# A three-deep decoder-layer pipeline: PSUM banks given to several tenants in each step, and all engines' orders rewritten

## The edit

PSUM is declared as four pairs of banks, and each product is given a bank, or a pair, by the place that it has in the step; several kinds of product pass through each bank in one step. Features use three pairs in turn, scores three, numerators two banks, probability transposes four. The orders of the calls on all engines are rewritten for that. The second feature transpose, both numerators, three of five probability transposes and three of four value products of an item move to the next step. The two copies of the key-value matrix move from VectorE to ScalarE. Feature maxima and subtractions, rotary products, and the three layer norms change places on VectorE; the statistics and their aggregation are split. All context values are projected in the second step; the bias products move from the first step to the second. The next item's `xT` is loaded as soon as the value projection has read it. Buffers of stage D take other places in SBUF. No product and no elementwise operation of a full step is dropped. The core of the diff:

```diff
-        PX = pb("psum_features", 1024)
-        PA = pb("psum_a", 512)
-        PS = pb("psum_scores", 1024)
-        PT = pb("psum_probs_t", 512)
-        PB = pb("psum_b", 512)
-        PC = pb("psum_c", 512)
+        pairs = [pb(f"psum_{2 * n}{2 * n + 1}", 1024) for n in range(4)]
+        bank = lambda n: pairs[n // 2][:, 512 * (n % 2):512 * (n % 2 + 1)]
+        k_bank, q_bank, v_bank, n_bank, kv_bank = bank(4), bank(2), bank(5), bank(7), bank(4)
+        f_banks, ft_banks = (pairs[2], pairs[0], pairs[1], pairs[0]), pairs[3]
+        num_banks, oT_bank, wo_bank, x1T_bank = (bank(3), bank(0)), bank(4), bank(7), bank(3)
+        xq_bank, qT_bank, s_banks = bank(6), bank(7), (pairs[3], pairs[1], pairs[1], pairs[0])
+        p_banks, o_banks = (bank(6), bank(5), bank(7), bank(6), bank(3)), (bank(5), bank(6))
+        obT_bank, wx_bank, x2T_bank, h_bank, zT_bank, c_bank = bank(2), bank(4), bank(5), bank(5), bank(4), bank(2)
...
             def features(b, u):
-                if u > 0:
-                    after(pe, f_sub, 4, b, u)
+                if u < 2:
+                    after(pe, k_out, 2, b, 2)
                 else:
                     after(pe, q_out, 2, b, 2)
...
             def scores(b, u):
                 if u == 0:
                     after(pe, qT_out, 1, b, 1)
                     after(pe, ktbd_s, 1, b, 1)
-                    after(pe, s_sub, 4, b - 1, 4)
-                else:
-                    after(pe, s_sub, 4, b, u)
...
# TensorE, step(a, b, c): the order of a full step after the change (waits left out)
+                    kq_proj(a, k_bank, w["ak"], k_mm)
+                    features_T(b, 1)
+                    numerators(b, 0)
+                    numerators(b, 1)
+                    probs_T(c, 2)
+                    probs_T(c, 3)
+                    kq_proj(a, q_bank, w["aq"], q_mm)
+                    probs_T(c, 4)
+                    transpose_rows(oT_bank, oa).then_inc(oaT_mm, 1)
+                    weigh_values(c, 1)
+                    rows_times(wo_bank, oaT, w["ao"]).then_inc(wo_mm, 1)
+                    features(a, 0)
+                    weigh_values(c, 2)
+                    weigh_values(c, 3)
+                    norms(a)
+                    transpose_rows(obT_bank, ob).then_inc(obT_mm, 1)
+                    features(a, 1)
+                    transpose_rows(x1T_bank, x1).then_inc(x1T_mm, 1)
+                    rows_times(wx_bank, obT, w["xo"]).then_inc(wx_mm, 1)
+                    rows_times(xq_bank, x1T, w["xq"]).then_inc(xq_mm, 1)
+                    values(a)
+                    features(a, 2)
+                    features(a, 3)
...
+                            last = nc.tensor.transpose(qT_bank[:, d * T + t * P:d * T + (t + 1) * P],
...
+                    transpose_rows(x2T_bank, x2).then_inc(x2T_mm, 1)
+                    kv(a, 0)
+                    scores(b, 0)
+                    kv(a, 1)
+                    scores(b, 1)
...
+                        last = project(h_bank[:, r * T:(r + 1) * T], lambda d: w["s12"][:, d, r * FH:(r + 1) * FH],
...
+                    kv(a, 2)
+                    probs_T(b, 0)
+                    kv(a, 3)
+                    features_T(a, 0)
+                    scores(b, 2)
+                    probs_T(b, 1)
...
+                        last = nc.tensor.transpose(zT_bank[:, t * FH:(t + 1) * FH], z[:, t * P:(t + 1) * P], ident)
...
+                    scores(b, 3)
+                    weigh_values(b, 0)
...
+                        last = mm(c_bank[:, t * D:(t + 1) * D], z[:, t * P:(t + 1) * P], w3c_s[:])
...
# ScalarE: new there
+            def key_values(b):
+                after(act, kv_mm, 1, b, 1)
+                after(act, num_mm, 2, b - 1, 2)
...
+                    cp(kvbd[64 * s:64 * s + 64, :, s * DV:(s + 1) * DV],
+                       src[64 * s:64 * s + 64, :, s * DV:(s + 1) * DV]).then_inc(kv_out, 1)
...
# VectorE, end of a full step
+                    s_maximum(b, 0)
+                    s_subtract(b, 0)
+                    s_maximum(b, 1)
+                    f_maximum(a, 3)
+                    s_subtract(b, 1)
...
+                    f_subtract(a, 3)
...
+                    s_maximum(b, 3)
+                    aggregate(c, stz, mvz, stz_s, mvz_s)
+                    s_subtract(b, 3)
...
+                    norm_a(a, 0)
+                    norm_a(a, 1)
```

More of the change, by code:

```diff
@@ L327, in step @@
             def step(a, b, c):
+                more = a is not None and not (isinstance(a, int) and a == B - 1)
                 if b is not None:
@@ L332, in step @@
                     if isinstance(b, int) and b == 1:
-                        sp.wait_ge(pre_act, VALUE_EVENTS)
+                        sp.wait_ge(pre_act, B // 2)
                     place_values(b)
-                if a is not None and not (isinstance(a, int) and a == B - 1):
+                if more:
+                    after(sp, v_mm, 1, a, 1)
                     load_x(a + 1)
@@ L339, in step @@
                     sp.dma_start(x2_dram.rearrange("(b t p) d -> b p t d", b=B, p=P)[c], x2[:]).then_inc(x2_stored, 16)
+                if more:
+                    after(sp, xb_done, 1, a, 1)
+                    load_rows(a + 1)
+                if c is not None:
                     after(sp, y3_sum, TT, c, TT)
@@ L372, in project, with pre_keys @@
                 return last
[L374 to L378, removed]
+            def pre_keys(i):
+                n, c, hb = CT // 2, i // 2, i % 2
                 if i == 0:
@@ L381, in pre_keys @@
                     pe.wait_ge(L["kx"], 32)
-                if c == 1:
-                    pe.wait_ge(pre_dve, 2 * hb + 2 + 2)
+                    pe.wait_ge(L["cols"], 32)
+                    pe.wait_ge(n_out, 1)
+                else:
+                    pe.wait_ge(pre_dve, 2 + 2 * i)
                 for r, name in enumerate(("xk", "xkr")):
-                    last = project(banks[r][:, 0:n], lambda d: w[name][:, d, c * P:(c + 1) * P],
+                    last = project(pre_banks[r][:, 0:n], lambda d: w[name][:, d, c * P:(c + 1) * P],
@@ L412, in pre_bias @@
-                mm(PB[:, D:2 * D], ones[0:1, :], rows[:, 1, :], False, True).then_inc(pre_pe, 1)
-                pe.wait_ge(pre_pool, 5)
[L414 to L421, removed]
+                    mm(bias_bank[:, 0:D], cols[:, BV + c:BV + c + 1].to_broadcast([P, P]), w["xo"][:, c, :], c == 0, False)
@@ L422, in kq_proj @@
                 for c in range(DC):
-                    last = project(PX[:, 512 * which + c * T:512 * which + (c + 1) * T], lambda d: weights[:, d, c * P:(c + 1) * P],
+                    last = project(bank[:, c * T:(c + 1) * T], lambda d: weights[:, d, c * P:(c + 1) * P],
                                    lambda d: xT[:, d, :], DC)
@@ L547, in step @@
                 second = isinstance(a, int) and a == 1
[L549 to L555, removed]
+                third = isinstance(a, int) and a == 2
                 if A:
+                    if second or third:
+                        after(pe, kv_out, 2, b, 2)
+                    elif Cc:
+                        after(pe, stz_s, TT, c - 1, TT)
@@ new lines, in step @@
+                    numerators(b, 0)
+                    if Cc:
+                        after(pe, s_sub, 4, c, 4)
+                    else:
+                        after(pe, f_sub, 4, b, 4)
+                    numerators(b, 1)
+                if Cc:
+                    if not Bb:
+                        after(pe, s_sub, 4, c, 1)
+                    probs_T(c, 2)
+                    if not Bb:
+                        after(pe, pt_out, GROUPS, c, 1)
+                    probs_T(c, 3)
+                elif second:
+                    pre_values(0)
+                    pre_values(1)
@@ L563, in step @@
+                if A:
+                    if second:
+                        after(pe, f_sub, 4, b, 3)
+                    elif third:
+                        after(pe, s_sub, 4, c, 3)
+                    elif Cc:
+                        after(pe, y3_sum, TT, c - 1, TT)
                     if first:
                         pe.wait_ge(L["qkw"], 32)
-                    kq_proj(a, 1, w["aq"], q_mm)
-                if Cc and not A:
-                    weigh_values(c, 3)
+                    kq_proj(a, q_bank, w["aq"], q_mm)
@@ L568, in step @@
+                if Bb:
+                    after(pe, o_a, 2, b, 1)
+                if Cc:
+                    if not Bb:
+                        after(pe, s_sub, 4, c, 3)
+                    probs_T(c, 4)
+                elif second:
+                    pre_values(2)
                 if Bb:
                     after(pe, o_a, 2, b, 2)
-                    transpose_rows(PA, oa).then_inc(oaT_mm, 1)
-                if Cc and A:
-                    weigh_values(c, 3)
-                values_in_step_1(3, 4)
+                    if A:
+                        after(pe, k_out, 2, a, 2)
+                    else:
```

(199 more changed lines are left out.)

485 lines of the change are left out of this document (192 added, 293 removed).

## What the kernel has to compute

```python
# 1. random-feature attention (64 features a head)
Q, K, V = heads(x @ Wq.T) / 4, heads(x @ Wk.T) / 4, heads(x @ Wv.T)
def phi(y):
    xw = einsum('bhtd,hmd->bhtm', y, proj)
    return exp(xw - max(xw, -1)) * exp(-0.5 * sum(y * y, -1)) + 1e-6
KV, Ksum = phi(K)^T @ V, sum(phi(K), tokens)
x = layernorm(x + merge(phi(Q) @ KV / (phi(Q) @ Ksum)) @ Wo.T + bo)
# 2. cross-attention to the context: rotary q and k, softmax over 77 keys
x = layernorm(x + merge(softmax(rope(q) @ rope(k)^T / 4) @ v) @ Wo.T + bo)
# 3. gated feed-forward for all rows; 512 rows are gathered, sent to the best of 8 experts
#    and to the shared one, weighted by their scores, and scattered back
h = ln(silu(x @ sw1.T + sb1) * (x @ sw2.T + sb2)) * g + b
x = layernorm(x + final_out(h @ sw3.T + sb3, experts))
```

## Where the time went without the edit

| what | before |
|---|---|
| median of 3 runs | 501.96 us (499.34 to 505.02) |
| the profiled execution, its own time | 503.08 us |
| its span in the trace | 501.3 us |
| TensorE (PE) busy | 436.4 us, 87% |
| TensorE weight loads (PEld), which overlap PE | 339.0 us, 68% |
| VectorE (DVE) busy | 327.9 us, 65% |
| ScalarE (ACT) busy | 168.8 us, 34% |
| GpSimd (POOL) busy | 112.4 us, 22% |
| granted TensorE clock, mean | 0.954 |

### Its profile

The page is one execution under the profiler, slowest core; times in us unless marked ns, Lnnn a source line. Parts: engine busy times, 40 slices in busy tenths (PEclk is TensorE's granted clock), DMA queues, the critical chain, the costliest instruction groups (busy, mean ns, idle before and its releaser), DMA issues.

```text
span 501.3 us, 7939 instructions
## 1 busy us (share of the span) xinstructions
PE 436.4 (87%) x2594; PEld 339.0 (68%) x2594; DVE 327.9 (65%) x720; ACT 168.8 (34%) x248; POOL 112.4 (22%) x169
## 2 busy tenths in 40 slices
PE   5798979998998899889999988998978684799980
PEld 3676857986786688678778866976765362465650
DVE  0976387288758857875886687588665342276783
ACT  2132245425524531643544255334502321023210
POOL 2034010031023012201402030140143004414234
PEclk9988999999999999999999999999989887599986
DMA  8901010002012010101010120110010011311100
GB/s 293 321 1 44 6 42 1 2 6 65 14 34 67 2 42 5 64 0 43 13 55 21 25 65 0 42 27 0 21 26 23 1 43 47 97 56 32 42 0 22
DMA packets 26592, 21.45 MB, mean 43 GB/s; under 512 B 13442, under 2 KB 22154, under 8 KB 26443
## 3 DMA queue, kind: packets, MB, share of 16 engines
q1 hardware_dynamic: 25272, 18.36, 12.0%
q0 software_dynamic: 576, 1.31, 1.1%
q10 hardware_dynamic: 722, 1.52, 0.9%
HBM read 13.99 MB, written 6.82 MB: 42 GB/s over the span
## 4 chain that ended last, share of the span: by engine, by line
PE 40%; issue 10%; DVE 10%; ACT 6%; POOL 2%; DMA 1%; DVEq 0%; ACTq 0%; POOLq 0%
PE psum_a L366 9%; PE psum_features L366 5%; PE psum_b L366 5%; PE psum_c L366 4%; PE psum_features L1494 3%; DVE smax L888 2%; PE psum_scores L366 2%; PE psum_probs_t L527 2%; PE psum_scores L1494 2%; ACT phi L742 2%; ACT phi L745 2%; DVE pr L893 1%; DVE fmax L866 1%; PE psum_a L1520 1%; PE psum_b L1520 1%
## 5 line engine op out<-in xcount | busy, mean ns | idle before, releaser
L749 ACT ACTIVATE pr<-pr 128x616 f32<-128x616 f32 x32 | 22.9, 717 | 66.6 <-DVE pr L893 66.6
L366 PEld LDWEIGHTS psum_b<-vbd,prT 128*128 128x128 f32 x320 | 38.4, 191 | 9.2 <-ACT prT L723 5.7
L366 PE MATMUL psum_b<-vbd,prT 128*128 128x68 f32 (+1 forms) x320 | 41.0, 276 | 1.4 <-ACT prT L723 1.2
L888 DVE TENSOR_REDUCE smax<-psum_scores 128x8 f32<-128x616 f32 x32 | 25.6, 799 | 25.6 <-PE psum_scores L366 25.6
L866 DVE TENSOR_REDUCE fmax<-psum_features 128x16 f32<-128x1024 f32 x32 | 39.1, 1222 | 3.7 <-PE psum_features L366 3.4
L366 PE MATMUL psum_features<-projbd,qk 64*128 64x256 f32 x256 | 36.7, 406 | 4.5 <-DVE phi L879 3.0
L1112 POOL TENSOR_SCALAR rs<-mv 128x2 f32<-128x2 f32 x24 | 4.6, 193 | 158.2 <-issue 134.0
L879 DVE TENSOR_TENSOR phi<-psum_features,shift 128x1024 f32<-128x1024 f32 x32 | 39.2, 1224 | 1.1
L742 ACT ACTIVATE phi<-phi 128x1024 f32<-128x1024 f32 x32 | 33.7, 1053 | 14.2 <-DVE phi L879 14.0
L366 PE MATMUL psum_features<-xT,weights 128*128 128x256 f32 x128 | 33.3, 409 | 5.7 <-DMA weights<-in_w_aq 5.7
L366 PEld LDWEIGHTS psum_a<-va,phi 128*128 128x128 f32 x256 | 31.7, 191 | 8.5 <-issue 7.9
(11 more groups left out here) (210 smaller groups left out, 823.3 us busy)
## 6 DMA issues: line engine op xcount, KB each, us to landing
xT<-in_xT SPq DMA_DIRECT2D x8, 256.0 KB, 2.7
xrow<-in_x SPq DMA_DIRECT2D x8, 256.0 KB, 3.0
w<-in_w_units SPq DMA_DIRECT2D x8, 256.0 KB, 2.6
x_rows<-x SPq DMA_DIRECT2D x8, 256.0 KB, 2.9
y_rows<-y SPq DMA_DIRECT2D x8, 256.0 KB, 2.1
out<-x SPq DMA_DIRECT2D x8, 256.0 KB, 2.1
w_units<-in_w_units SPq DMA_DIRECT2D x1, 1024.0 KB
cst<-in_cst ACTq DMA_DIRECT2D x1, 845.0 KB, 7.9
```

What stands on the lines that cost most here:

```text
L366: return nc.tensor.matmul(o, l, r, start=start, stop=stop)
L749: nc.scalar.activation(pr[:, u, 0:HALF], pr[:, u, 0:HALF], ACT.Exp, scale=SCALE).then_inc(s_exp, 1)
L888: nc.vector.tensor_reduce(smax[:, u, :].rearrange("p (s j) -> p s j", s=2), banks(PS[:]), AX_X, ALU.max).then_inc(s_max, 1)
```

## Expected

TensorE's instruction order was taken to bound the third to eighth steps, with matmul time a floor. Wins of 12 us in six steps, 2 in the second, 2 draining and 1 opening make 17: 501.96 becomes 485 us, between 475 and 497.

## Measured

The edit saved 6.1% of the run time.

The kernel after takes 471.81 us (median of four runs, 471.17 to 472.24) against 502.89 us before in the same comparison: a ratio of 0.9388, 95% interval 0.933 to 0.9445. The profiled executions' spans are 501.3 and 470.5 us, so the traces have 30.8 us to explain.

A forecast was written before the change was run, and what follows sets the result against it.

The forecast's parts named there:

- What bounds a full step: TensorE's order: Third to eighth step: bound by TensorE's instruction order; a 44.90 us middle step has TensorE busy 42.23, VectorE 32.97.
- Matmul time is a floor: Middle step: TensorE's matmul time is untouched by the change; all it can win lies in the gaps, 2.4 us of waits.
- The win of a step: Five loop steps and the one before them: each wins about 2.0 of its 2.4 us of waits, 12 us together.
- Fillers win 2 us in the two draining stretches: Draining stretches, idle 8.8 and 11.0 us: more filler wins 2 us, while the last batch's chain stays serial.
- The opening and the second step win 3 us: Opening waits for loads and wins 1 us; the second step, 44.55 busy of 48, wins 2.
- The copies moved to ScalarE: Two key-value copies go from VectorE to ScalarE, busy only 18.68 of 44.90 us; no separate win stated.
- The thin margins: Second scores, first key-value product, x2 transpose: operands early by 0.1 to 0.5 us; failing by 3.5 in seven steps, about 510.

## Looking back

### Why the prediction was right in direction and too small

**The main cause.** A full step went from 44.90 to 41.17 us because TensorE no longer waits in it: the new order puts other work between a product and the result that it needs, and it can do so because a product no longer has to wait until the product before it has been read out of the same bank. All four waits listed in the old step were for operands (score exponentials, rotated queries, feature exponentials, copied probabilities), so what removes them is the new order: other work stands ahead of the product, or the operand comes earlier. That this order needs the free banks is shown: with the feature wait and the score waits alone put back on the new order, the step took 45.11 us and the kernel 503.04 us, as slow as before. The other side is shown only in part. With one feature product moved to banks of its own in the old kernel, the step stayed at 44.90 us, but nothing had waited there. With two products moved as fillers in the old kernel, the two waits that they filled, 0.85 and 0.89 us, came back as one of 1.7, and the step fell by 0.73 us to 44.17; the kernel took 507.56 us, since four other steps of its trace ran at a granted clock of 0.93. Scores with banks of their own in the old order, a more thorough order in the old banks, and VectorE's new order by itself were not tried.

The Trainium skill's page "Perfetto Trace Analysis", section "Matmuls", says that independent matmul groups should rotate through different PSUM banks so that the reading of one overlaps the next group's matmuls. The step of 45.11 us with the waits put back agrees; the unchanged 44.90 us, with one product moved in the old order, is a case in which one more bank pair was worth nothing.

**What bounds a full step: TensorE's order.** Right for the kernel before: with the new order, and the banks that it needs, the step fell by 3.73 us. After the change no wait of TensorE is listed in six steps, and 41.14 of 41.17 us are busy.

**"Matmul time is a floor", 42.23 us busy: this step failed.** The prediction took all of TensorE's listed busy time as untouchable and let the change win only part of the listed waits. The same matmuls are listed as busy for 41.14 us after the change, 1.09 less, and TensorE's idle time in a step went from 2.67 to 0.03 us; together that is 3.73. So listed busy time is not a floor: it depends on what stands behind a product. The profile models where a product ends, and the third feature product took 1.98 us from its start to the next one, of which 0.85 are listed as a wait, which leaves 1.13. The fourth took 1.26 us with no wait listed. With another kind of product right behind it a feature product took 1.06 us, in both kernels, and two back to back took 0.97 each. How much of the 1.09 us is hidden waiting and how much is the change from one kind of product to another was not separated. The win of a step was sized at 2.0 of 2.4 us of listed waits, and it was 3.73; in the five loop steps 19.15 us came instead of 10, in the step ahead of them 3.47 instead of 2.0. This is 10.6 of the 13.8 us by which I was short.

The same page of the Trainium skill, section "Identifying the Most-Contended Engine", calls the matmuls' busy share a poor measure of how near a kernel is to its limit, and points to the arithmetic done against the peak and to the share of weight loading instead. Here the busy share of 94% (42.23 of 44.90 us) left 2.67 us, and the step lost 3.73, which agrees. The share of weight loading rose from 78% (34.98 of 44.90) to 85% (35.07 of 41.17).

**Fillers win 2 us in the two draining stretches.** Wrong size, 5.48 us, and the mechanism is shown in part. The stretch up to the last score product fell from 37.43 to 32.32 us, with more matmuls in it; it had 8.9 us of listed waits and now has 2.4, and its granted clock rose from 0.91 to 1.00. The stretch behind it, the last item's serial chain, gave 0.4. About half of the gain comes from the score products that need not wait for one another: with the score waits put back, alone or with the feature wait, the first stretch took 34.97 and 34.98 us. That the other half comes from the products left over from the step before, as fillers, is read from the timeline and was not tested alone, and the risen clock is a part of it that was not separated.

**The opening and the second step win 3 us.** The sum was right, by luck: the third step begins 3.0 us earlier. I had put 1 us on the opening and 2 on the second step; the second step began 4.34 us earlier and itself took 1.34 us longer (44.48 against 43.14), and some of the work was only put off, since about 56 matmuls fewer are listed by then.

**The copies moved to ScalarE.** The prediction counted nothing for them in a step. Right: with the copies back on VectorE the step was 41.16 us. The kernel took 476.04 us, since the first copies then came late in the opening; I had not looked there.

**The thin margins could fail and make the kernel slower, to 510 us.** They held: the second score product, the first key-value product and the transpose of x2, for which 0.1 to 0.5 us were left by the old durations, show no wait. What a late VectorE chain would have cost was not tested. Waits of another kind, for a bank, show how little slack the step has: the score waits alone cost 2.53 us a step, and the feature wait alone 1.44.

### What to carry to other kernels

Where an engine is almost always busy and its step repeats, measure each product from its start to the next start, with a wait ahead of it and without, before calling its busy time a floor. A bank that holds one kind of product ties that product to the reading of its predecessor; give such products different banks and, in the same change, an order that issues them early: here the new order with the old waits won nothing in a step, two moves in the old banks won 0.73 us, and both together 3.73. A single wait filled with other work can come back at the next product of the same chain, so follow the chain through the engines that read the banks.

### What the runs showed of the hardware that was not expected

Waits of under 2 us in the middle of a busy stretch were followed, some of the time, by a stretch of half clock. In the kernel with two moved products, TensorE was idle for 1.95 us, and in the next 6.55 us the granted clock was 0.52 of full speed, so mostly the lower level of 1.2 GHz; a key-value product there took 2.02 us instead of 1.13. Its timeline, two later steps:

```profile
218.73 0.66 PE L527 MATMUL psum_probs_t<-cst,pr 128*128 128x128 f32 x4 [1.71 <-ACT pr L748]
219.32 0.81 PE L366 MATMUL psum_scores<-ktbd,qT 64*128 64x308 f32 x4
220.05 2.02 PE L366 MATMUL psum_a<-va,phi 128*128 128x96 f32 x8
...
265.63 0.66 PE L527 MATMUL psum_probs_t<-cst,pr 128*128 128x128 f32 x4 [1.71 <-ACT pr L748]
266.22 0.79 PE L366 MATMUL psum_scores<-ktbd,qT 64*128 64x308 f32 x4
266.94 1.13 PE L366 MATMUL psum_a<-va,phi 128*128 128x96 f32 x8
```

The same wait of 1.71 us was followed by the slow clock in one step and not in the next. Such a step costs about 2.7 us (46.90 against 44.18). With the feature and score waits put back on the new order, a wait of 1.35 us was followed by it too (the feed-forward product behind it took 3.62 us instead of 1.99, and the step had a granted clock of 0.96), and one of 1.34 us in the next step was not. The kernel before spread from 497.04 to 507.11 us over 19 runs, the kernel after from 471.17 to 472.24 over four; over whole executions the granted clock was 0.966 in the fastest of the 19 and 0.936 in the slowest, and 0.954 to 0.958 in the four. With no waits in the full steps the clock stays at 1.00 there in the profiled execution, which fits; the steps of the other executions are not on record.
